# Attention and routed experts in one kernel: LayerNorm begins with one batch, the placing of tokens is cut in three, late parks move to GpSimd's queue

## The chip, the cores and the metric

One core of a Trainium2 chip. The metric is the device time of one execution in microseconds, the median of several runs; lower is better. The core has TensorE (matrix products), VectorE, ScalarE and GpSimd (elementwise work) and SyncE, which here only issues transfers. Each engine runs its own list of instructions in order, and they meet by semaphores. DMAs issued by SyncE or GpSimd run on 16 shared DMA engines.

## The reference

x is 16 batches of 512 tokens of 128 numbers. One transformer block, all in float32:

```python
xn = layernorm(x)                                  # mean and variance of each token, no weights
qkv = xn @ Wqkv.T + bqkv                           # 16 heads of 8
attn = softmax(q @ k.T / sqrt(8)) @ v              # inside each batch
g = softmax(xn @ gate_w + gate_b)                  # 8 experts
topk_vals, topk_idx = top_k(g, 2)
h = gelu(xn @ w1[e] + b1[e]); h = gelu(h @ w2[e] + b2[e]); y_e = h @ w3[e] + b3[e]
out = x + (attn @ Wo.T + bo) + sum over the two chosen e of g_e * y_e
```

## The kernel before

Tokens lie as TILES = 64 tiles of 128 tokens, CH = 4 tiles a batch. There are three stages.

**Run-up.** SyncE loads x and 14 constants. VectorE does LayerNorm in four groups of four batches: `statistics(i)`, then ScalarE's `deviation(i)` (square root), then `normalise(i)`, in place in `xn`. TensorE transposes each batch (`turn`), projects it (`q`, `k`, `v`) and makes the gates' logits. The order is written by hand in three lists, which TensorE and ScalarE both follow: `AHEAD_OF_MAX`, `BESIDE_MAX` (steps laid between the 64 tiles of batch 0's row maxima, spread by `due`) and `BEHIND_MAX`. ScalarE moves projections out of PSUM; those of batch 3 and up are parked in HBM (`park_qk`, `park_v`, on SyncE's queue) and come back one batch at a time. Some parking buffers lie in the ring `probs`, which the first exponentials overwrite, so ScalarE waits in batch 0 at unit 1 for the park of batch 14, at unit 3 for the row writes of batch 2 (whose source lies in the ring) and at unit 8 for the park of batch 15. GpSimd splits q and k of a batch into three bf16 parts (`split(g)`, eight operations); SyncE writes the parts as stacked rows to HBM (`write_rows`, six transfers of 384 KB) and reads them back by quads of heads (`read_rows`). GpSimd and VectorE choose the two experts of each token (`route`).

**Attention,** 16 units of four heads and 128 keys per batch. In unit (b, u) TensorE makes scores, ScalarE exponentials (L891), TensorE the product with v (L966), and in between TensorE and VectorE make the row maxima of a batch ahead (`max_stream`: L922 into psM and psX, L1213). At unit 12 `split_max` splits the finished maxima in three bf16 parts, and `max_turn` transposes them (L929). ScalarE copies half of the outputs at unit 8 of each batch (L903). In units 1 to 4 the output of batch b-1 is finished by `chain`: `out0` to `out3`, `att_turn`, `wo`. VectorE's step `wo` (L1264) adds x, the bias and the attention's result in place into `xn`; so it waits until that batch's rows of `xn` have been scattered (`scattered(b)`) and until GpSimd has made `xres` (`add_bias(b)`). TensorE's next maxima in that PSUM bank wait for it.

GpSimd's list during attention, in order within a unit: scatters whose unit has come, gathers, `combine`, then by unit

```python
if u == 2 and has_next(b):
    place_v(b + 1)
    if b == 0:
        place()
if u == 6 and has_qk(b):
    split(b + 3)
if u == UNITS // 2:
    add_bias(b)
```

`place` computes the slot of each token at its two experts (L606 to L633), the spare slots (L635 to L642) and the expert of each of 72 expert tiles (L644 to L650). `scatter(t)` writes a tile's normalised rows to its two slots in HBM by two indirect transfers (L659), due from unit `scatter_unit(t)`; 16 spares follow (L665). On SyncE, `write_rows(b + 3)` waits for `split(b + 3)`, with all of its later issues behind.

**Experts,** 72 tiles of 256 slots, between batches 6 and 7. SyncE loads rows and weights for it; ahead of the first stands `scattered_all`, at the start of batch 6 in its list. After it the attention of batches 7 to 15 goes on, while GpSimd gathers the experts' outputs and combines.

## Time and profile before

| | us |
|---|---|
| median of 3 runs | 1144.18 |
| lowest and highest | 1143.1, 1144.48 |
| profiled execution, its own time | 1147.02 |
| its span | 1144.8 |
| TensorE busy, share of the span | 1083.1, 95% |
| VectorE busy | 798.7, 70% |
| ScalarE busy | 712.4, 62% |
| GpSimd busy | 548.6, 48% |
| mean granted TensorE clock | 0.987 |

The span is the part of the execution that the profile covers. Busy shares are averages over stages that have different limits. Starts in rows are microseconds from the start of the span.

### The profile page before, as it was taken

To read this page: it belongs to the slowest core of one execution; us is meant where nothing else is said; L and a number is where in the kernel's file an instruction comes from. 1 tells how busy PE (TensorE), PEld (TensorE's weight loads), DVE (VectorE), ACT (ScalarE), POOL (GpSimd) and SP (SyncE) were. 2 spreads that over 40 slices of the span, in tenths; PEclk is the share of its full clock that TensorE was granted. 3 is DMA by queue.
4 is the path that set the end of the run, shared out by engine and by line. 5 is a ranking of instruction groups with operands and counts; after the bars stand their busy time and mean duration, and the time that the engine had idled before them with its cause. 6 is when DMAs were issued, how large, how long until landed. Compare 5 with 4: busy or idle time off the path is not lost.

```text
span 1144.8 us, 31526 instructions
## 1 busy us (share of the span) xinstructions
PE 1083.1 (95%) x12962; PEld 588.2 (51%) x12962; DVE 798.7 (70%) x1514; ACT 712.4 (62%) x943; POOL 548.6 (48%) x682
## 2 busy tenths in 40 slices
PE   3899995999999999999999999999999999999987
PEld 2533342444443444798989988644444444444432
DVE  7897893899999999322222222499999999999920
ACT  2634672677766777544444444676777777777686
POOL 2323587877878732000000000286786866865623
PEclk9999996999999999999999999999999999999999
DMA  5776516366374574888877777327547375374110
GB/s 170 245 264 199 167 26 205 105 204 197 83 236 150 148 226 120 244 237 234 227 231 237 234 223 235 114 71 218 165 126 216 90 221 175 90 206 110 44 39 19
DMA packets 134836, 193.20 MB, mean 169 GB/s; under 512 B 13718, under 2 KB 107766, under 8 KB 134646
## 3 DMA queue, kind: packets, MB, share of 16 engines
q1 hardware_dynamic: 125990, 173.35, 50.5%
q0 software_dynamic: 8704, 17.84, 5.4%
q8 instruction: 103, 1.69, 0.6%
q14 instruction: 39, 0.32, 0.1%
HBM read 118.69 MB, written 72.35 MB: 167 GB/s over the span
## 4 chain that ended last, share of the span: by engine, by line
PE 78%; DVE 9%; POOL 4%; DMA 3%; issue 2%; SPq 2%; ACT 2%; POOLq 0%; DVEq 0%; ACTq 0%
PE psV L966 17%; PE psS L922 16%; PE psM L922 13%; PE psS L1041 11%; PE psS L1054 6%; PE psS L1030 5%; PE psX L922 5%; DVE mx L1213 5%; DVE xn L1205 2%; PE psX L998 1%; PE psS L1022 1%; ACT probs L891 1%; SPq L398 1%; DVE stats L1186 1%; PE psX L1003 1%
## 5 line engine op out<-in xcount | busy, mean ns | idle before, releaser
L891 ACT ACTIVATE probs<-psS 128x1024 f32<-128x1024 f32 x512 | 501.3, 1022 | 198.4 <-PE psS L922 190.9
L1213 DVE TENSOR_REDUCE mx<-psM 128x1 f32<-128x512 f32 x772 | 503.9, 683 | 51.3 <-PE psM L922 42.7
L922 PE MATMUL psS<-qstack,kstack 75*32 75x512 bf16 x4096 | 317.0, 382 | 5.8 <-ACT probs L891 4.2
L922 PE MATMUL psM<-kstack,qstack 72*32 72x512 bf16 x3088 | 290.5, 384 | 6.8 <-DVE mx L1213 3.2
L689 POOL DMA_INDIRECT w_e<-slot_outs,slots x128 | 122.2, 954 | 342.5 <-ACT probs L891 312.2
L966 PE MATMUL psV<-probs,v_s 128*32 128x512 f32 x2048 | 270.0, 599 | 0.6 <-ACT probs L891 0.6
L922 PEld LDWEIGHTS psM<-kstack,qstack 72*32 72x32 bf16 x3088 | 84.6, 95 | 207.8 <-DVE mx L1213 154.5
L1213 DVE TENSOR_REDUCE mx<-psX 128x1 f32<-128x512 f32 x252 | 171.4, 680 | 5.4 <-PE psX L922 3.4
L922 PEld LDWEIGHTS psS<-qstack,kstack 75*32 75x32 bf16 x4096 | 109.9, 97 | 104.2 <-ACT probs L891 18.1
L1041 PE MATMUL psS<-h,w_e 128*128 128x256 f32 x576 | 148.0, 380 | 0.6 <-ACT h L823 0.6
L1276 DVE TENSOR_TENSOR ys<-psS,w_e 128x256 f32<-128x256 f32 x72 | 30.6, 425 | 159.5 <-PE psS L1054 159.5
L659 POOL DMA_INDIRECT slot_rows<-xn,slots x128 | 123.5, 965 | 37.6 <-issue 31.2
L828 ACT ACTIVATE h<-psS,w_e 128x256 f32<-128x256 f32 x144 | 68.3, 474 | 110.7 <-PE psS L1041 110.7
L922 PE MATMUL psX<-kstack,qstack 72*32 72x512 bf16 x1008 | 101.2, 384 | 14.9 <-DVE xn L1264 13.8
L1041 PEld LDWEIGHTS psS<-h,w_e 128*128 128x128 f32 x576 | 98.0, 190 | 8.5 <-ACT h L823 1.0
L966 PEld LDWEIGHTS psV<-probs,v_s 128*32 128x32 f32 x2048 | 66.4, 111 | 41.2 <-issue 2.0
L823 ACT ACTIVATE h<-psS,w_e 128x256 f32<-128x256 f32 x144 | 60.5, 471 | 27.9 <-PE psS L1030 27.9
L1054 PEld LDWEIGHTS psS<-w_e,h 128*128 128x128 f32 x576 | 75.6, 191 | 4.3 <-ACT h L828 0.5
L1054 PE MATMUL psS<-w_e,h 128*128 128x128 f32 x576 | 76.2, 275 | 0.3 <-ACT h L828 0.3
L1030 PE MATMUL psS<-xT,w_e 128*128 128x256 f32 x288 | 73.9, 379 | 0.0
L705 POOL TENSOR_SCALAR w_e<-w_e,gate 128x128 f32<-128x128 f32 x120 | 42.7, 376 | 57.7 <-ACT probs L891 32.2
L922 PEld LDWEIGHTS psX<-kstack,qstack 72*32 72x32 bf16 x1008 | 28.1, 95 | 75.9 <-DVE mx L1213 41.9
(179 smaller groups left out, 795.1 us busy)
## 6 DMA issues: line engine op xcount, KB each, us to landing
w_e<-in_wall SPq DMA_DIRECT2D x72, 578.0 KB, 4.0
stack_rows<-parts SPq DMA_DIRECT2D x90, 384.0 KB
qstack<-stack_rows SPq DMA_DIRECT2D x64, 288.0 KB
kstack<-stack_rows SPq DMA_DIRECT2D x64, 288.0 KB
xs<-slot_rows SPq DMA_DIRECT2D x72, 128.0 KB, 3.9
slot_outs<-ys SPq DMA_DIRECT2D x72, 128.0 KB, 4.0
qk_f<-qk_rows SPq DMA_DIRECT2D x13, 512.0 KB
xn<-in_x SPq DMA_DIRECT2D x8, 512.0 KB, 5.7
```

The costliest lines, as they stand in the source:

```text
L659: pool.indirect_dma_start(out=xs_d, out_offset=bass.IndirectOffsetOnAxis(ap=slots[:, k, t:t + 1], axis=0), in_=xn[:, t, :], in_offset=None ...
L689: pool.indirect_dma_start(out=gathered[g % 2][:, CH * k + c, :], out_offset=None, in_=ys_d, in_offset=bass.IndirectOffsetOnAxis(ap=slots[: ...
L705: pool.tensor_scalar(rows[:, c, :], rows[:, c, :], (gate1, gate2)[k][:, t:t + 1], 0.0, ALU.mult, ALU.add).then_inc(s_weigh, 1)
L823: act.activation(h1[:, c, :], psS[:, 0, c * SLOT:(c + 1) * SLOT], ACT.Gelu, bias=w_e[t % WBUFS][:, BIAT + c:BIAT + c + 1]).then_inc(s_h1, 1)
L828: act.activation(h2[:, c, :], psS[:, MID_BANKS[c], 0:SLOT], ACT.Gelu, bias=w_e[t % WBUFS][:, BIAT + 2 + c:BIAT + 3 + c]).then_inc(s_h2, 1)
L891: act.activation(probs[:, u % CH, 2 * half:2 * half + 2, :], psS[:, 2 * half:2 * half + 2, :], ACT.Exp, scale=SCALE).then_inc(s_exp, 1)
L922: mm = pe.matmul(dst[32 * n:32 * (n + 1), :], lhsT[:, 32 * n:32 * (n + 1)], rhs, start=True, stop=True, tile_position=(0, 32 * n))
L966: mm = pe.matmul(psV[32 * j:32 * (j + 1), :], v_s[par][:, kc, at:at + 32], probs[:, u % CH, j, :], start=(kc == 0 and not second), stop=(k ...
L1030: mm = pe.matmul(psS[:, 0, c * SLOT:(c + 1) * SLOT], w[:, c * P:(c + 1) * P], xT[t % 2][:, :], start=True, stop=True)
L1041: mm = pe.matmul(psS[:, MID_BANKS[c], 0:SLOT], w[:, at:at + P], h1[:, k, :], start=(k == 0), stop=(k == 1))
L1054: mm = pe.matmul(psS[:, 2, c * P:(c + 1) * P], h2[:, k, c * P:(c + 1) * P], w[:, at:at + D], start=(k == 0), stop=(k == 1))
L1213: dve.reduce_max(mx[:, i % CH, col:col + 1], max_banks[max_bank(g, i)], AX.X).then_inc(s_mx, 1)
```

## The change

LayerNorm goes in five groups, of batches 0, 1 to 3, 4 to 7, 8 to 11 and 12 to 15, and signals each batch. Batch 0's x is loaded first, then the six constants of the projections with a semaphore of their own, then the rest. A square root on one column ahead of everything loads ScalarE's table. Batch 13's projections go beside batch 0's maxima. Parks of batches 13 to 15 are issued by GpSimd behind `split(2)`, with a semaphore each, and not by SyncE behind `write_rows(2)`. `place` is three functions: slots at batch 0 unit 2, spares at batch 1 unit 10, experts' tiles at batch 2 unit 10. Scatters spread over 79 units instead of 76. `split_max` uses tensor_tensor operations, and the sign goes into the rows of ones, now -1.

```diff
@@ names, semaphores, lists @@
-        LN_GROUPS = 4
+        LN_BATCHES = (0, 1, 4, 8, 12, NB)
+        LN_GROUPS = len(LN_BATCHES) - 1
+        def group_tiles(i):
+            return CH * LN_BATCHES[i], CH * LN_BATCHES[i + 1]
-        CONSTANTS = 16 * 14
+        LATE = 13
+        s_late_qk = [sem(f"s_late_qk{i}") for i in range(NB - LATE)]
+        s_late_v = [sem(f"s_late_v{i}") for i in range(NB - LATE)]
+        s_first = sem("s_first")
+        FIRST_CONSTANTS, CONSTANTS = 16 * 6, 16 * 8
-        BESIDE_MAX = BESIDE_MAX + sum([project(g) for g in range(6, 13)], [])
-        BEHIND_MAX = sum([project(g) for g in range(13, NB)], [])
+        BESIDE_MAX = BESIDE_MAX + sum([project(g) for g in range(6, 14)], [])
+        BEHIND_MAX = sum([project(g) for g in range(14, NB)], [])
+        def qk_parked(eng, g):
+            if g < LATE:
+                eng.wait_ge(s_park_qk[g % 3], 16 * (g // 3))
+            else:
+                eng.wait_ge(s_late_qk[g - LATE], 16)
         def scatter_unit(t):
-            return 8 + 76 * t // TILES
+            return 8 + 79 * t // TILES
         def spare_unit(k):
-            return 84 + k // 2
+            return 87 + k // 2
@@ SyncE @@
+            load_x(0, 1, 0)
+            for dst, src in ((ident_s[:, :], ident), (wq_s[:, :], wq), (bq_s[:, :], bq), (wk_s[:, :], wk),
+                             (bk_s[:, :], bk), (wv_s[:, :], wv)):
+                sp.dma_start(dst, src).then_inc(s_first, 16)
+            load_x(1, 2, 1)
+            load_x(2, 4, 1)
...
             write_rows(2, 1, 0, first_parts[2])
-            for g in range(13, NB):
-                park_qk(g)
-                park_v(g)
@@ GpSimd @@
-            pool.memset(mT[0:32, :], 1.0).then_inc(s_kones, 1)
+            pool.memset(mT[0:32, :], -1.0).then_inc(s_kones, 1)
...
-            pool.wait_ge(s_xn, LN_GROUPS)
+            pool.wait_ge(s_xn, NB)
...
             split(2, first_f[2], first_parts[2])
+            for g in range(LATE, NB):
+                pool.wait_ge(s_qf, g + 1)
+                pool.wait_ge(s_kf, g + 1)
+                pool.dma_start(qk_d[g], qk_out[g % 3].rearrange("p s t -> p (s t)")).then_inc(s_late_qk[g - LATE], 16)
+                pool.wait_ge(s_v_f, g + 1)
+                pool.dma_start(v_d[g], v_outs[(g - 1) % 3]).then_inc(s_late_v[g - LATE], 16)
...
                         if b == 0:
-                            place()
+                            place_slots()
...
+                    if (b, u) == (1, 10):
+                        place_spares()
+                    if (b, u) == (2, 10):
+                        place_tiles()
@@ ScalarE @@
-            act.wait_ge(s_const, CONSTANTS)
+            act.wait_ge(s_gpad, 2)
+            act.activation(warm[:, :], gw_s[:, NE:NE + 1], ACT.Sqrt)
             deviation(0)
+            act.wait_ge(s_first, FIRST_CONSTANTS)
...
-                        act.wait_ge(s_park_qk[2], 16 * 4)
+                        qk_parked(act, 14)
@@ TensorE @@
-                    if g % 4 == 0:
-                        pe.wait_ge(s_xn, g // 4 + 1)
+                    pe.wait_ge(s_xn, g + 1)
...
-                max_tiles(1, BEHIND_TILES * n // 7, BEHIND_TILES * (n + 1) // 7)
+                max_tiles(1, BEHIND_TILES * n // 4, BEHIND_TILES * (n + 1) // 4)
@@ VectorE @@
-                dve.tensor_scalar(part[0], mx[:, :, :], -1.0, None, ALU.mult).then_inc(s_mp, 1)
+                dve.tensor_tensor(part[0], mx[:, :, :], mx[:, :, :], ALU.max).then_inc(s_mp, 1)
...
-                dve.scalar_tensor_tensor(out=mr[:, :, :], in0=mx[:, :, :], scalar=-1.0, in1=part[0], op0=ALU.mult,
-                                         op1=ALU.subtract).then_inc(s_mp, 1)
+                dve.tensor_tensor(mr[:, :, :], mx[:, :, :], part[0], ALU.subtract).then_inc(s_mp, 1)
...
-                dve.tensor_copy(part[1], mr[:, :, :]).then_inc(s_mp, 1)
+                dve.tensor_tensor(part[1], mr[:, :, :], mr[:, :, :], ALU.max).then_inc(s_mp, 1)
...
             statistics(0)
             normalise(0)
+            statistics(1)
+            normalise(1)
             dve.wait_ge(s_const, CONSTANTS)
```

## Rows read from the trace of the kernel before

**Rows 1.** The page: granted TensorE clock in 40 slices, tenths

```profile
PEclk9999996999999999999999999999999999999999
```

**Rows 2.** Windows: stretch, length, busy time of each engine, granted clock, DMA share, GB/s

```profile
60.00:99.00 39.00, 35.74 (x283) 14.66 (x282) 38.06 (x66) 14.10 (x21) 10.64 (x12) 1.00 0.72 244
...
107.00:119.30 12.30, 10.46 (x115) 3.97 (x113) 9.34 (x15) 4.52 (x6) 0.00 (x0) 1.00 0.94 338
...
176.00:191.30 15.30, 1.52 (x33) 0.58 (x25) 0.92 (x3) 1.94 (x2) 12.07 (x13) 0.65 0.96 296
191.30:204.80 13.50, 13.49 (x108) 4.92 (x112) 7.62 (x13) 4.10 (x4) 10.58 (x12) 0.51 0.33 101
```

**Rows 3.** Timeline of ScalarE: the middle copy of batches 0, 1, 2, 4, 5

```profile
140.24 0.60 ACT L903 ACTIVATE ot<-psV 128x512 f32<-128x512 f32 x1
...
207.26 0.60 ACT L903 ACTIVATE ot<-psV 128x512 f32<-128x512 f32 x1
...
253.54 0.60 ACT L903 ACTIVATE ot<-psV 128x512 f32<-128x512 f32 x1
...
345.38 0.60 ACT L903 ACTIVATE ot<-psV 128x512 f32<-128x512 f32 x1
...
394.72 0.60 ACT L903 ACTIVATE ot<-psV 128x512 f32<-128x512 f32 x1
```

**Rows 4.** Timeline of the start: start, duration, engine, operation [idle before, releaser]

```profile
5.92 3.19 DVE L1186 BATCH_NORM_STATS2 stats<-xn 128x6 f32<-128x128 f32 x16 [4.51 <-DMA xn<-in_x]
...
11.99 0.25 DVE L1203 RECIPROCAL small<-small 128x16 f32<-128x16 f32 x1 [1.77 <-ACT small L806]
12.28 4.19 DVE L1205 TENSOR_SCALAR xn<-xn,small 128x128 f32<-128x128 f32 x16
...
24.33 1.16 POOL L563 TENSOR_TENSOR parts<-qk_r,parts 128x512 bf16<-128x512 f32 x1
24.38 1.15 DVE L1193 TENSOR_TENSOR small<-stats 128x16 f32<-128x16 f32 x1
...
46.66 0.27 DVE L1338 TENSOR_REDUCE spare_j<-xs 128x1 f32<-128x128 f32 x1
```

**Rows 5.** Timeline ahead of batch 0's second exponentials

```profile
105.13 1.16 POOL L563 TENSOR_TENSOR probs<-qk_r,probs 128x512 bf16<-128x512 f32 x1
...
106.52 5.50 SPq L398 DMA_DIRECT2D stack_rows<-probs  x6
...
114.32 1.15 SPq L406 DMA_DIRECT2D qk_rows<-probs  x1
...
119.32 3.77 ACT L891 ACTIVATE probs<-psS 128x1024 f32<-128x1024 f32 x4 [4.79 <-DMA qk_rows<-probs]
...
124.56 1.29 POOL L678 TENSOR_TENSOR v_s<-v_f,bv_s 128x512 f32<-128x512 f32 x1 [18.27 <-DMA v_f<-v_rows]
```

**Rows 6.** Timeline of GpSimd: `place`, split 3, scatters of batch 0

```profile
139.72 0.20 POOL L618 TENSOR_SCALAR xT<-xT 128x8 f32<-128x8 f32 x1 [1.87 <-issue]
...
151.28 0.29 POOL L636 TENSOR_TENSOR xT<-xT 128x8 f32<-128x8 f32 x1
...
158.65 1.15 POOL L647 TENSOR_SCALAR w_e<-iota_s,xT 128x72 f32<-128x72 f32 x2
...
165.78 0.62 POOL L556 TENSOR_SCALAR parts<-qk_f 128x512 bf16<-128x512 f32 x1
...
174.11 1.19 POOL L659 DMA_INDIRECT slot_rows<-xn,slots  x1 [0.29 <-POOL parts L563]
...
184.39 0.96 POOL L659 DMA_INDIRECT slot_rows<-xn,slots  x1 [0.30 <-issue]
```

**Rows 7.** Timeline of VectorE: batch 0's addition into xn

```profile
190.47 0.69 DVE L1264 TENSOR_TENSOR xn<-psX,xres 128x512 f32<-128x512 f32 x1 [14.38 <-DMA slot_rows<-xn,slots]
```

**Rows 8.** Timeline of VectorE: one operation of batch 4's `split_max`

```profile
355.44 1.99 DVE L1224 CAST mparts<-mr 128x64 bf16<-128x64 f32 x1
```

**Rows 9.** Waits of the whole kernel: total us, times, longest

```profile
PE psX L929 <- DVE mparts L1226: 4.9, 6, 1.6
```

More of the change, by code:

```diff
@@ L64, in build_block_kernel @@
         prio_s, iota_s = sb("prio_s", [P, NE]), sb("iota_s", [P, ETILES])
+        warm = sb("warm", [P, 1])
         stats, small = sb("stats", [P, TILES, 6]), sb("small", [P, 6, TILES])
@@ L366, in _, with load_x @@
         def _(sp):
-            for dst, src in ((xn[:, 0:2 * CH, :].rearrange("p (b c) d -> p b (c d)", c=CH), x_v[0:2]),
-                             (xn[:, 2 * CH:4 * CH, :].rearrange("p (b c) d -> p b (c d)", c=CH), x_v[2:4])):
-                sp.dma_start(dst, src.rearrange("b p k -> p b k")).then_inc(s_x[0], 16)
-            for dst, src in ((ident_s[:, :], ident), (wq_s[:, :], wq), (wk_s[:, :], wk), (wv_s[:, :], wv),
-                             (wo_s[:, :], wo), (bq_s[:, :], bq), (bk_s[:, :], bk),
-                             (bv_s[:, :], bv.partition_broadcast(P)), (bo_s[:, :], bo.partition_broadcast(P)),
+            def load_x(first, last, group):
+                sp.dma_start(xn[:, CH * first:CH * last, :].rearrange("p (b c) d -> p b (c d)", c=CH),
+                             x_v[first:last].rearrange("b p k -> p b k")).then_inc(s_x[group], 16)
+            load_x(0, 1, 0)
[4 more added lines that the diff above has]
+            load_x(2, 4, 1)
+            for dst, src in ((wo_s[:, :], wo), (bv_s[:, :], bv.partition_broadcast(P)), (bo_s[:, :], bo.partition_broadcast(P)),
                              (gw_s[:, 0:NE], gate_w), (gb_s[:, :], gate_b.partition_broadcast(P)),
@@ L599, in route, with place_slots @@
                 pool.tensor_tensor(pair_b, picks[0], picks[1], ALU.add).then_inc(s_pick, 1)
-            def place():
+            def place_slots():
                 in_tile, total, tmp = wide[0], wide[1], wide[1]
@@ L1086, in run_up @@
                 elif kind == "gates":
+                    pe.wait_ge(s_const, CONSTANTS)
                     pe.wait_ge(s_gx, 4 * g + 4)
@@ L1330, in _ @@
             dve.memset(ones_b, 1.0).then_inc(s_cst, 1)
-            statistics(1)
-            for i in range(1, LN_GROUPS):
+            statistics(2)
+            for i in range(2, LN_GROUPS):
                 if i + 1 < LN_GROUPS:
```

39 lines of the change are left out of this document (23 added, 16 removed).

## The prediction

> **What bounds the kernel now.** I read the page first. Its row of granted clock has one hole, in the seventh of 40 slices [rows 1], though GpSimd is busy for only half of the span. So I asked for busy time by stage [rows 2], then for the one ScalarE copy that every batch makes in its middle, as a pacemaker [rows 3]. Undisturbed batches are (345.38 - 253.54) / 2 = 45.9 us apart: there TensorE is full, and nothing in this change shortens it. Two intervals are longer: batch 0 to batch 1 takes 67.0, which is 21.1 over, and batch 4 to batch 5 takes 49.3, which is 3.4 over. The third place to look at is the run-up ahead of batch 0's first exponentials.
>
> The 21.1: VectorE reaches the addition L1264 of batch 0 14.4 us before it can run, because the eight indirect writes of batch 0's rows have not landed [rows 7]. TensorE waits behind it for the PSUM bank: 1.5 us busy in 15.3. Then it works 13.5 us at 0.51 of the clock, its lower level of 1.2 GHz, and gets about 7 us less done [rows 2]. GpSimd made the writes late: it ran all of `place` (slots, spares, experts' tiles) and the split of batch 3 ahead of the first of them [rows 6].
>
> **The change, part by part.** Times without a label are before's.
>
> *Start.* A LayerNorm group of 16 tiles costs VectorE 4.3 us of statistics and small operations (5.9 to 10.2), and 4.2 of normalising [rows 4]. With one batch first, x lands at some 4.3 (an estimate: a quarter of the bytes that landed by 5.9), four tiles take 2.1 + 1.3, and the 1.77 us wait behind the table load goes to the warm-up. First transposes: 8 instead of 16.7. But the sum must be followed on VectorE, which does all five groups before it reads the logits at 46.7: the total of tiles is the same, one group more costs about 1.5 (small operations and a handshake), batches 1 to 3 land only near 9.3, behind six constants, and VectorE stands about 1.3 for them. Against that it starts 1.6 earlier and saves the 1.5 of the table load; GpSimd's first split now falls on 12 tiles of normalising, not 16, which I put at 1 us less. Gain 1.0, bounds -1 and 2.5. Splitting the signal per batch costs nothing: TensorE is ahead of VectorE by the end of this stage either way.
>
> *One more projection beside the maxima, two behind.* From 60 to 99 VectorE is busy 38.1 of 39.0 and TensorE 35.7 [rows 2]. Three more projection steps fit the 3.3 us that TensorE has left almost exactly, so they cost between 0 and 3; I take 0.5. Behind the maxima three steps go, and first scores come about 2.5 us sooner. That is no gain by itself, as the next part ends later.
>
> *Late parks on GpSimd's queue.* Split 2 ends at 106.3 [rows 5]. Now SyncE issues six row writes (5.5 us), then the parks; batch 14's park, which frees the ring blocks of unit 1, lands at 119.3 after 4.8 us of ScalarE idle. In the new order the six parks go from GpSimd, idle there for 18 us, in parallel. Price of one: the row that is nearest is the indirect write, 0.96 plus 0.30 [rows 6]; bounds 0.5 and 3. The third is out by 110 and lands near 114 to 115. Then unit 3 waits for the row writes. All of this is 4.6 MB, and the 16 engines moved 338 GB/s in that window [rows 2]: no order lets everything land before about 119.5. Unit 3 ran at about 124.0, after the four exponentials of units 1 and 2 and a gap. That is some 4.5 us at that point, of which 0.5 is the net of the two parts above. VectorE's own chain of batch 0, 56 tiles at 0.6 (38.1 us for 66 instructions [rows 2]), begins 3 us sooner and loses its stop of 2.2, which agrees. Batch 0's gain: 5.0, bounds 2 and 7.
>
> *`place` in three parts.* SyncE's load of batch 1's v is no longer behind six parks, but it shares the same full engines; I let it land at 121 to 122.5 instead of 124.5 [rows 5]. GpSimd starts the slots 2.5 earlier, and its wait of 1.9 for VectorE's tile count mostly goes [rows 6]. The slots end at 151.3 now, so at 147 then. Spares (7.4) and experts' tiles (7.1) are taken out [rows 6]. The chain from the end of `place` to the landing is 165.8 to 190.5, 24.7 us, with the same traffic: 147 + 24.7 = 171.7. VectorE wants it at 190.47 - 14.38 = 176.1, minus 5.0: 171.1. So the stall is nearly exactly closed. I leave 1.5 for what remains, a short stop and some low clock; bounds 0 and 7. Gain 21.1 - 1.5 = 19.6.
>
> What is late next: 14.5 us of `place` come back onto GpSimd at batch 1 unit 10 and batch 2 unit 10. With the new spread a batch has 13 tiles of two writes at 1.27 (32.9), one split (8.3), one v and one bias (2.9): 43.5 after overlaps, against 45.9. So GpSimd gains back 2.4 per batch and runs without a pause. Adding up from 147, batch 3's bias is done at 304; its addition on VectorE comes 35.9 after the middle copy (176.1 - 140.2), so in new time it is due at 140.2 - 5 + 3 x 45.9 + 35.9 = 308.8. Margin 5. In batch 2 it is 10, in batch 4 it is 7. SyncE waits for split 6 for about 18 us, with the last row loads of batch 5 behind; they land near 313 and are wanted at 316. The last spares leave near 406; SyncE stands at the gate of the expert stage until about 409, holding batch 8's first row loads and the experts' loads. The expert stage begins on TensorE near 432. Cost 0 with these margins.
>
> *The maxima's split in tensor_tensor form.* In the interval that is 3.4 too long a cast took 1.99 instead of 0.2, across an indirect write and a GpSimd addition [rows 8]. TensorE's whole idle time behind these four operations is 4.9 us, six times [rows 9]. Does the new form escape? Only in part: at 24.38 a VectorE TENSOR_TENSOR on 16 elements took 1.15, just as long as the GpSimd TENSOR_TENSOR that began at 24.33 [rows 4]. A GpSimd addition will hold the new form as well, and in batch 1 GpSimd's split 4 now falls on it. I take 3.4 back, lose 1.0 in batch 1 and gain 0.6 elsewhere: 3.0, bounds 0 and 6.8.
>
> A rule speaks against this part. The Trainium skill, "SBUF — State Buffer", section "Who interferes with whom", says that a VectorE instruction with two SBUF inputs contends with a GpSimd instruction that reads SBUF, and that tensor_tensor has no two-port mode. By it the indirect write lets the new form pass and the addition doesn't; the row at 24.38 agrees with the second half.
>
> Sum: 5.0 + 19.6 + 3.0 = 27.6. The profiled execution took 1147.0 for a span of 1144.8; it would take 1119.4. The median of the runs shown is 1144.2, 2.8 less than the profiled one, so **1116.6**.
>
> **Rivals.**
> 1. *GpSimd's chain stays late.* Its start hangs on one load in a burst that fills the engines. If that load still lands at 124.5, or each park holds GpSimd 3 us, the writes land 3 to 5 us after they are wanted. TensorE idles as long and falls to the lower clock for some us more, as at 191.3. Cost 5 to 8: 1120 to 1125. For it: 107 to 119.3 is at 0.94 DMA share. Against: that load no longer waits for the some 6 us in which SyncE issued the parks. Chance 0.17.
> 2. *The three-part place comes back as a wait.* The bias of batch 3 or SyncE's row loads miss their point by a few us, once or twice: 3 to 8 us, 1119 to 1125. For it: margins of 3 and 5 us on a path of 150 us. Chance 0.12.
> 3. *The start gives more.* Row writes land before 118 and the new form never waits: 5.0 becomes 7 and 3.0 becomes 6, the remainder is 0, so 1110 to 1112. Chance 0.12.
> 4. *Slower than before.* Same place as rival 2, but GpSimd doesn't recover: if a scatter costs 1.5 instead of 1.27, a batch asks 49.5 us of GpSimd. Every addition L1264 from batch 2 on then waits for its bias, 3.6 us per batch plus the backlog at the gate and the low clock at each. It decides only from a lag 30 us above mine, since it must eat all 27.6: 1145 to 1150. Against it: the pitch is 1.27 from 174.11 to 184.39 with the bias taken out [rows 6]. Chance 0.02.
>
> **How the numbers follow.** Forecast 0.57 (its own range 1113 to 1119.5); rivals as above. Rivals 1 and 2 reach to 1125, rival 3 to 1110. The range is 1110.5 to 1125. Within 0.2% (2.3 us, about what a measurement of this kernel can tell) would need two rivals together: 0.02. Faster 0.96, slower 0.02.
>
> **What would show it.** Middle copy of batch 0 near 135 and of batch 1 near 182; granted clock without the hole; L1264 of batch 0 waiting under 2 us for slot_rows; ScalarE's first long wait behind stack_rows, not qk_rows; first transposes near 8 but the first maximum only 1 us sooner; batch 4 to 5 at 45.9. Wrong if batch 1's copy is past 187, if GpSimd's bias appears as releaser of L1264 in batches 3 to 5, or if the interval into the expert stage is longer than now.

## The result and the profile after

| | before | after |
|---|---|---|
| median of 10 runs, us | 1144.33 | 1137.97 |
| lowest and highest, us | 1142.47, 1149.44 | 1134.82, 1141.34 |
| profiled execution, span, us | 1144.8 | 1135.0 |
| middle copies of batches 0, 1, 2, us | 140.24, 207.26, 253.54 | 145.34, 192.33, 239.69 |
| middle copies of batches 5, 6, 15, us | 394.72, 440.61, 1120.36 | 377.48, 430.19, 1110.31 |

The changed kernel takes 0.9929 of the time before (95% interval 0.9905 to 0.9953), 8.1 us less by this ratio and 6.4 less by the medians. The forecast was 27.6 less. The direction was right, the size three to four times too large, and 1138.0 lies outside the range of 1110.5 to 1125.

By the middle copies, the last one comes 10.1 us sooner. Batch 0 lost 5.1, the interval from batch 0 to 1 gave 20.0, batch 1 to 2 lost 1.1, batch 4 to 5 gave 3.4 and batch 5 to 6 lost 6.8; the rest lost 0.3.

In the page, the hole of [rows 1] is gone:

```profile
PEclk9899999999999899999999999999999999999999
```

The second and the fourteenth digit are 8 now: two new places at a lower clock. The timelines show where the rest of the 27.6 went. First VectorE at batch 0's addition, which answers to [rows 7]:

```profile
181.96 0.69 DVE L1306 TENSOR_TENSOR xn<-psX,xres 128x512 f32<-128x512 f32 x1 [0.76 <-DMA slot_rows<-xn,slots]
```

It waits 0.76 us in place of 14.38, and the interval from batch 0 to 1 is 47.0 in place of 67.0. This is the main part of the change, and it worked. Next, ScalarE: the rows that answer to [rows 3] and to the fourth of [rows 5].

```profile
119.81 3.77 ACT L933 ACTIVATE probs<-psS 128x1024 f32<-128x1024 f32 x4 [2.27 <-DMA qk_rows<-probs]
...
128.66 1.94 ACT L933 ACTIVATE probs<-psS 128x1024 f32<-128x1024 f32 x2 [5.09 <-DMA stack_rows<-probs]
...
145.34 0.60 ACT L945 ACTIVATE ot<-psV 128x512 f32<-128x512 f32 x1
...
377.48 0.60 ACT L945 ACTIVATE ot<-psV 128x512 f32<-128x512 f32 x1
...
430.19 0.60 ACT L945 ACTIVATE ot<-psV 128x512 f32<-128x512 f32 x1
```

Batch 0's middle copy is 5.1 us later than before, not 5.0 sooner. It hangs on the landing of batch 2's row writes (the wait of 5.09). And batch 5 to batch 6 takes 52.7, where the kernel before took 45.9; its long interval, batch 4 to 5, is 45.9 now. The windows of the run-up, columns as in [rows 2]:

```profile
48.00:52.00 4.00, 3.61 (x22) 1.84 (x23) 2.27 (x11) 1.20 (x2) 3.43 (x4) 0.62 0.27 110
52.00:56.00 4.00, 4.00 (x24) 1.76 (x26) 1.91 (x3) 1.20 (x2) 3.65 (x4) 0.52 0.00 0
...
66.00:105.00 39.00, 35.98 (x270) 14.48 (x270) 36.13 (x60) 14.86 (x23) 11.11 (x12) 1.00 0.64 203
...
120.00:130.00 10.00, 7.03 (x108) 2.23 (x104) 7.65 (x13) 4.91 (x6) 0.00 (x0) 1.00 0.92 305
130.00:145.00 15.00, 15.00 (x208) 5.46 (x200) 12.49 (x23) 10.03 (x11) 12.33 (x17) 0.89 0.30 90
```

From 48 to 56 the clock is at its lower level for most of the time, in the middle of the first maxima. GpSimd and SyncE in the run-up, answering to [rows 5] (GpSimd's rows first, then SyncE's):

```profile
102.44 1.27 POOL L625 TENSOR_TENSOR xs<-w_e 128x512 bf16<-128x512 f32 x1 [5.06 <-DVE w_e L1355]
...
110.58 1.15 POOL L589 TENSOR_TENSOR probs<-qk_r,probs 128x512 bf16<-128x512 f32 x1
...
112.05 0.77 POOL L791 DMA_DIRECT2D qk_rows<-w_e  x1 [0.31 <-POOL probs L589]
...
130.84 1.27 POOL L708 TENSOR_TENSOR v_s<-v_f,bv_s 128x512 f32<-128x512 f32 x1 [14.88 <-DMA v_f<-v_rows]
...
155.74 0.25 POOL L659 TENSOR_SCALAR slots<-ys 128x64 uint32<-128x64 f32 x1
...
111.97 6.82 SPq L427 DMA_DIRECT2D stack_rows<-probs  x6
...
121.69 1.15 SPq L510 DMA_DIRECT2D v_f<-v_rows  x1
```

Split 2 ends at 111.7, before at 106.3 [rows 5], because the routing ahead of it in GpSimd's queue is late: its last operation starts at 102.44, before at 96.92. The six row writes have landed 16.9 us after the split's end, at 128.6. Before it was 9.8 us, at 116.1 (both by the completion signals in the traces), and ScalarE did not wait for them at all. Its unit 3 then waited for TensorE alone:

```profile
123.99 1.95 ACT L891 ACTIVATE probs<-psS 128x1024 f32<-128x1024 f32 x2 [0.89 <-PE psS L922]
```

The parks are cheap to issue, 0.77 us for the first. But batch 1's v lands at 130.7, before at 124.4, and the slots end at 156.0 where the forecast had 147.

### The profile page after: what moved, and what is told of

The parts are those of the page before. It is cut to its first block, busy times and chain, and to the rows that moved or that the text cites. A ratio compares the mean times of both kernels' runs of the same rounds, so it can differ in the third digit from the quotient of the medians.

```text
span 1135.0 us, 31553 instructions
## 1 busy us (share of the span) xinstructions
PE 1087.2 (96%) x12962; PEld 591.8 (52%) x12962; DVE 803.0 (71%) x1522; ACT 712.8 (63%) x945; POOL 552.8 (49%) x688
## 4 chain that ended last, share of the span: by engine, by line
PE 80%; DVE 9%; POOL 3%; DMA 3%; issue 2%; ACT 2%; SPq 1%; POOLq 0%; ACTq 0%; DVEq 0%
PE psV L1008 17%; PE psS L964 16%; PE psM L964 13%; PE psS L1083 11%; PE psS L1096 6%; PE psX L964 5%; PE psS L1072 5%; DVE mx L1256 4%; DVE xn L1247 2%; PE psX L1040 1%; PE psS L1064 1%; ACT probs L933 1%; DMA stack_rows<-probs 1%; DVE stats L1228 1%; SPq L427 1%
## 5 line engine op out<-in xcount | busy, mean ns | idle before, releaser
L964 PEld LDWEIGHTS psS<-qstack,kstack 75*32 75x32 bf16 x4096 | 110.7, 97 | 103.2 <-ACT probs L933 19.3
L1083 PE MATMUL psS<-h,w_e 128*128 128x256 f32 x576 | 148.0, 380 | 0.6 <-ACT h L863 0.6
L689 POOL DMA_INDIRECT slot_rows<-xn,slots x128 | 123.8, 967 | 37.5 <-issue 31.4
L1311 DVE COPY xT<-psS 128x256 f32<-128x256 f32 x72 | 30.6, 425 | 49.2 <-PE psS L1064 49.1
```

What stands on the lines that cost most here:

```text
L689: pool.indirect_dma_start(out=xs_d, out_offset=bass.IndirectOffsetOnAxis(ap=slots[:, k, t:t + 1], axis=0), in_=xn[:, t, :], in_offset=None ...
L964: mm = pe.matmul(dst[32 * n:32 * (n + 1), :], lhsT[:, 32 * n:32 * (n + 1)], rhs, start=True, stop=True, tile_position=(0, 32 * n))
L1083: mm = pe.matmul(psS[:, MID_BANKS[c], 0:SLOT], w[:, at:at + P], h1[:, k, :], start=(k == 0), stop=(k == 1))
```

## The experiments

Each group was timed beside the kernel before, which took 1144.2 us beside e1 to e4, 1145.3 beside e5 to e8, 1146.4 beside e9 to e12 and 1147.5 beside e13 to e16. So medians compare within a group, and between groups only the ratios do. The intervals are 0.2 to 0.4% to either side (2.6 to 4.5 us), so the times tell few of these kernels apart. The traces' middle copies tell where time went, but one trace is one execution, and the executions of one kernel lie 3 to 15 us apart. The profiled one was the fastest of its kernel in e12 and e16 and the slowest in e3 and e9. Columns: batch to batch, from the middle copies. "b15" is the last middle copy.

| kernel | median us | ratio to before (95%) | b0 at | b0-b1 | b1-b2 | b5-b6 | b15 at |
|---|---|---|---|---|---|---|---|
| before | | 1 | 140.2 | 67.0 | 46.3 | 45.9 | 1120.4 |
| after | 1138.0 | 0.9929 (0.9905-0.9953) | 145.3 | 47.0 | 47.4 | 52.7 | 1110.3 |
| e1 after, old split of maxima | 1133.6 | 0.9905 (0.9882-0.9928) | 146.1 | 46.6 | 46.3 | 47.1 | 1105.6 |
| e2 before + `place` in three | 1128.9 | 0.9868 (0.9843-0.9894) | 140.3 | 46.8 | 46.3 | 47.0 | 1101.1 |
| e3 after, old start | 1133.4 | 0.9901 (0.9879-0.9923) | 145.7 | 46.6 | 47.3 | 49.2 | 1108.6 |
| e4 after, parks on SyncE | 1138.0 | 0.9940 (0.9917-0.9964) | 148.0 | 47.4 | 47.4 | 51.1 | 1113.4 |
| e5 after, project 6 ahead | 1136.7 | 0.9932 (0.9905-0.9959) | 151.3 | 46.6 | 47.3 | 49.4 | 1113.5 |
| e6 after, project 13 behind | 1137.9 | 0.9931 (0.9905-0.9958) | 142.8 | 47.7 | 47.3 | 49.3 | 1107.3 |
| e7 after, signals per group | 1135.7 | 0.9921 (0.9898-0.9944) | 146.2 | 47.1 | 47.6 | 48.1 | 1109.2 |
| e8 after, split 2 in the gaps | 1138.9 | 0.9956 (0.9929-0.9983) | 148.7 | 46.6 | 47.4 | 47.9 | 1110.7 |
| e9 e2 + parks on GpSimd | 1130.7 | 0.9867 (0.9832-0.9902) | 138.1 | 54.0 | 46.3 | 47.1 | 1107.3 |
| e10 e2 + tensor_tensor split | 1131.5 | 0.9871 (0.9834-0.9908) | 140.2 | 47.4 | 47.4 | 51.2 | 1105.3 |
| e11 e9 + split 2 in the gaps | 1134.4 | 0.9894 (0.9857-0.9931) | 147.6 | 46.6 | 46.3 | 46.9 | 1109.1 |
| e12 e2 + start | 1132.5 | 0.9890 (0.9851-0.9929) | 140.8 | 46.6 | 46.4 | 47.1 | 1101.8 |
| e13 e9 + slots first | 1128.6 | 0.9853 (0.9822-0.9885) | 138.2 | 47.2 | 49.2 | 47.6 | 1101.2 |
| e14 e2 + slots first | 1133.9 | 0.9889 (0.9862-0.9916) | 142.1 | 47.2 | 47.8 | 49.2 | 1107.6 |
| e15 after + filler | 1133.1 | 0.9880 (0.9845-0.9915) | 144.3 | 47.4 | 47.4 | 48.1 | 1106.4 |
| e16 e13 + start | 1132.7 | 0.9876 (0.9849-0.9903) | 140.9 | 47.2 | 49.3 | 47.6 | 1103.0 |

**e1: the split of the maxima, undone.**

```
-dve.tensor_tensor(part[0], mx, mx, ALU.max)        # and the two others
+dve.tensor_scalar(part[0], mx, -1.0, None, ALU.mult)
-pool.memset(mT[0:32, :], -1.0)
+pool.memset(mT[0:32, :], 1.0)
```

> The changed kernel with one part undone: the maxima are split in the old form (tensor_scalar by -1, scalar_tensor_tensor, tensor_copy, and the k stacks' ones back to +1). Theory A (the tensor_tensor form is held up by GpSimd's additions, in batch 0's run-up, batch 1 and batch 5): this kernel is 4 to 8 us faster than the changed one, with batch 5 to 6 back from 52.7 us to 46 to 49, batch 0 to 1 at 46, and batch 0 itself about 1 us sooner. Rival (the place in time of GpSimd's work decides, not the form): within 2 us of the changed kernel, one interval of batches 4 to 6 again 3 us or more over 45.9.

Faster by 4.4 us in the medians, by 2.7 in the ratios, whose intervals overlap, and by 4.8 at b15. So theory A's 4 to 8 us is not shown by the times, but b1-b2 and b5-b6 fell to 46.3 and 47.1 as it had it. Batch 0 was not sooner. VectorE and GpSimd in the changed kernel's batch 5:

```profile
387.06 0.83 DVE L1262 TENSOR_TENSOR mparts<-mx 128x64 bf16<-128x64 f32 x1
387.93 0.23 DVE L1264 TENSOR_TENSOR mr<-mx,mparts 128x64 f32<-128x64 f32 x1
388.19 0.51 DVE L1266 TENSOR_TENSOR mparts<-mr 128x64 bf16<-128x64 f32 x1
388.73 1.21 DVE L1268 TENSOR_TENSOR mparts<-mr,mparts 128x64 bf16<-128x64 f32 x1
...
388.71 1.15 POOL L589 TENSOR_TENSOR parts<-qk_r,parts 128x512 bf16<-128x512 f32 x1
```

An operation of 128 x 64 that takes 0.22 us alone takes 1.21 when GpSimd's addition began 0.02 us ahead of it. In the run-up the same: 1.21 at 106.47 beside GpSimd's at 106.45; in e1 VectorE's and GpSimd's both start at 107.00, and VectorE's takes 0.23. The old form isn't free of it: in e1's batch 5 its SCALAR_TENSOR_TENSOR took 1.15 and its last operation 0.54. The sum over the kernel, changed kernel and then e1, answering to [rows 9]:

```profile
PE psX L971 <- DVE mparts L1268: 8.1, 8, 1.8
```
```profile
PE psX L971 <- DVE mparts L1269: 3.9, 7, 1.0
```

**e2: `place` in three parts, alone** (the kernel before with `place_slots`, `place_spares`, `place_tiles` and the later spread of the scatters).

```
-                            place()
+                            place_slots()
+                    if (b, u) == (1, 10): place_spares()
+                    if (b, u) == (2, 10): place_tiles()
```

> The kernel before with one part done alone: place in three parts, with the later spread of the scatters. Theory A (this part gave all it was forecast to, and the other parts lost 10 us in the run-up): batch 0's middle copy stays at 140.2, batch 1's comes near 187, and the kernel takes 1124 to 1128, some 18 us less than before and 10 to 13 us less than the changed kernel. Rival (the slots end 2.5 us or more later than in the changed kernel, whose GpSimd no longer waited for SyncE, so a stall of 3 to 6 us stays at batch 0's addition): 1128 to 1133.

As theory A had it, 0.9 us above its range: 0.9868 (0.9843 to 0.9894), b15 19.3 us sooner, the span 18.0 shorter (1126.8). This one part alone is faster than all parts together, by 7 us in the ratios, whose intervals are apart, and by 9 in the medians. And its batch 4 to 5 takes 45.9 with the old form of `split_max`: the stall of [rows 8] went with `place` and not with the form.

One thing got worse. From batch 6's middle copy (418.2) to batch 7's, across the expert stage, it takes 319.0 us, before and in the changed kernel 316.7. TensorE waits there for a row load of batch 8 that SyncE could not issue until its gate had opened, at 412.0:

```profile
428.99 0.40 PE L930 MATMUL psM<-kstack,qstack 72*32 72x512 bf16 x4 [1.92 <-DMA kstack<-stack_rows]
```

It is so in e12 as well (319.8). In the changed kernel batch 6 comes 12 us later, at 430.2, and the wait doesn't show.

**e3: the start, undone** (with it all constants first and the old order of the run-up; the signals per batch stay).

```
-LN_BATCHES = (0, 1, 4, 8, 12, NB)
+LN_BATCHES = (0, 4, 8, 12, NB)
-act.activation(warm[:, :], gw_s[:, NE:NE + 1], ACT.Sqrt)
```

> The changed kernel with one part undone: LayerNorm in four groups of 16 tiles, all constants ahead of TensorE and ScalarE, no warm-up of the square root, the old order of the run-up. Theory A (the early start makes TensorE arrive early at the first maximum, idle 2.5 us and then work at 1.2 GHz for some 8 us): the clock from 48 to 56 is 1.00, second logits come 3 us sooner, the first maximum turn near 104.8, batch 0's middle copy near 142.3, and the kernel is 2 to 4 us faster than the changed one. Rival (the low clock is covered, because VectorE bounds the stretch anyway): within 1 us.

The median is 4.5 us less (3.2 by the ratios, whose intervals overlap), but b0 didn't move (145.7). Theory A's account of batch 0 was not tested by this edit: TensorE still idled 1.98 us ahead of the first maximum, since the signals per batch stayed, and the clock fell here too (0.50 from 52 to 56). What the trace shows gained came later, b5-b6 among it.

**e4: the late parks back on SyncE, behind the row writes.**

```
 write_rows(2, 1, 0, first_parts[2])
+for g in range(LATE, NB):   # waits as before, on SyncE; the loop on GpSimd goes
+    sp.dma_start(qk_d[g], ...).then_inc(s_late_qk[g - LATE], 16)
+    sp.dma_start(v_d[g], ...).then_inc(s_late_v[g - LATE], 16)
```

> The changed kernel with one part undone: the six late parks are issued by SyncE behind the row writes, with semaphores of their own as in the changed kernel. Theory A (the engines of the DMA are full from 108 to 130, so the parks from GpSimd only took the row writes' share): row writes land 3 to 5 us sooner, near 124, batch 14's park some 5 us later, near 125, so units 1 to 3 start at about the same time, batch 0's middle copy within 1.5 us of 145.3, and the kernel within 2 us of the changed one. Rival (as the prediction had it, parks in parallel gain 4.5): middle copy near 150 and 3 to 6 us slower.

The medians are equal, and the middle copy is 2.6 us later (148.0), between the two theories. Batch 14's park landed at 124.8, as theory A said, and the row writes at 121.5, even sooner than its 124. That is 9.2 us after the end of split 2, where it was 16.9 with the parks from GpSimd. So the parks from GpSimd do take the row writes' share of the DMA engines. With them behind the writes, ScalarE waits for the park instead, and after that wait TensorE works at 0.50 from 125 to 130 and holds up unit 3:

```profile
124.89 1.94 ACT L933 ACTIVATE probs<-psS 128x1024 f32<-128x1024 f32 x2 [6.19 <-DMA qk_rows<-probs]
...
131.88 1.94 ACT L933 ACTIVATE probs<-psS 128x1024 f32<-128x1024 f32 x2 [2.51 <-PE psS L964]
```

**e5 to e8, sent together, ask what holds batch 0.**

```
e5 -  quads_of("turn", 8, 12) + project(5)
e5 +  quads_of("turn", 8, 12) + project(5) + project(6)
e6 -  BESIDE_MAX + sum([project(g) for g in range(6, 14)], [])
e6 +  BESIDE_MAX + sum([project(g) for g in range(6, 13)], [])
e7 -  pe.wait_ge(s_xn, g + 1)
e7 +  pe.wait_ge(s_xn, 4 * (g // 4) + 4 if g else 1)
e8 +  split(2, first_f[2], first_parts[2], (k,))   # in route(), one side per k
e8    write_rows(2, ...) moved ahead of write_max(0, 0)
```

> The changed kernel with batch 6's projections moved ahead of the first maximum, into the 2.5 us that TensorE idles there. Theory B (the idle time throws TensorE to 1.2 GHz, and the first maxima then come 3 us late; batch 0's middle copy is set by the landing of the row writes, and these by the end of the routing on VectorE): the gap is under 1 us, the clock from 48 to 56 is 1.00, second logits near 60, the routing's last GpSimd operation near 98, row writes land near 125, middle copy near 141.5, and the kernel is 3 to 5 us faster than the changed one. Rival (VectorE or the DMA engines set it): under 1 us.

A miss for both theories: b0 at 151.3. ScalarE could not store batch 6's q, since its buffer was not parked yet, and TensorE did nothing from 52 to 56:

```profile
54.02 0.69 ACT L892 ACTIVATE ot<-psS,bq_s 128x512 f32<-128x512 f32 x1 [6.95 <-DMA qk_rows<-ot]
```

> The changed kernel with batch 13's projections behind the maxima again, as before. Theory B (three more steps for TensorE beside the maxima cost 2.3 us there, since TensorE and VectorE take turns and neither hides the other's work): the routing's last GpSimd operation comes 2 to 3 us sooner than in the changed kernel, near 100, row writes land near 126.5, middle copy near 143. Rival (as the prediction had it, they cost 0.5): under 1 us sooner.

Theory B: middle copy at 142.8, 2.5 us sooner. The routing's last operation came only 1.0 sooner, at 101.4, since the clock was low for longer here (0.56, 0.50 and 0.66 from 48 to 60). But from VectorE's second logits (64.01) to that operation it took 37.4 us, in the changed kernel 39.7: the 2.3 of theory B. In the medians nothing shows.

> The changed kernel with one detail undone: TensorE's turns wait for the whole LayerNorm group again, not for the batch. Theory B (these finer signals are what brings TensorE to the first maximum 2 us early, where it idles and loses its clock): ScalarE's last copy ahead of the maxima comes near 48 in place of 45.9, the idle time ahead of the first maximum is under 1.2 us, the clock from 48 to 56 stays at 1.00, middle copy near 142. Rival (the early arrival comes from the constants and the one-batch group): no difference.

Half a hit. The idle time ahead of the first maximum was 0.61 us and the clock stayed at 1.00 from 44 to 60, so it is the signals per batch that bring TensorE there early. But the LayerNorm's last groups came 3.9 us later (VectorE's logits at 51.73 in place of 47.85), since `deviation` stands in ScalarE's queue behind copies that now waited. b0 146.2: nothing won.

> The changed kernel with GpSimd's split of batch 2 put into the two gaps of the routing (4.1 and 5.1 us, one side in each), and its six row writes issued by SyncE ahead of the first row of maxima. Theory B (batch 0's middle copy hangs on the landing of these row writes, 16.7 us after GpSimd's split ends; the routing stands ahead of that split): split ends near 103 in place of 111.7, the writes fill DMA engines that were idle from 105 to 112, land near 120, and the middle copy comes near 138, 6 to 8 us sooner than in the changed kernel; the kernel takes 1130 to 1133. Rival (batch 0 is set by TensorE's own work after the maximum's turn): under 2 us sooner.

A miss. The split ended at 102.0, the row writes went out from 102.25, and no unit waited for them. But the maxima's rows, issued behind them, took until 114.8 (SyncE), and TensorE stood until 120 and then worked at 0.50 (ScalarE):

```profile
102.25 5.02 SPq L427 DMA_DIRECT2D stack_rows<-probs  x6
107.88 0.90 SPq L452 DMA_DIRECT2D max_rows<-mT  x1
114.83 0.26 SPq L457 DMA_DIRECT2D qstack<-max_rows  x1
...
120.82 1.02 ACT L934 ACTIVATE probs<-psS 128x1024 f32<-128x1024 f32 x1 [6.59 <-PE psS L965]
```

**e9: parks on GpSimd, added to e2.**

```
-for g in range(13, NB): park_qk(g); park_v(g)      # SyncE
+for g in range(LATE, NB):                          # GpSimd, behind split 2
+    pool.dma_start(qk_d[g], ...); pool.dma_start(v_d[g], ...)
```

> The kernel before with two parts done: place in three parts, and the six late parks issued by GpSimd behind the split of batch 2, with semaphores of their own. Start, projections and the old form of the split stay. Theory C (in full DMA engines an earlier park only moves the row writes back, so parks from GpSimd are worth 0 to 2 us at batch 0): middle copy of batch 0 at 138.5 to 140.5, kernel 1126 to 1129. Rival (as the prediction had it, the parks' part is worth the 4.5 us of unit 3): middle copy near 136, kernel near 1124.5.

Middle copy 138.1, so the parks are worth 2.1 us there, near theory C. Unit 1 opened 3.2 us sooner than in e2 (119.35), but unit 3 had to wait for the row writes and gained only 1.1 (124.02 in e2):

```profile
116.18 2.13 ACT L926 ACTIVATE probs<-psS 128x1024 f32<-128x1024 f32 x2 [0.85 <-DMA qk_rows<-probs]
...
122.93 2.86 ACT L926 ACTIVATE probs<-psS 128x1024 f32<-128x1024 f32 x3 [1.75 <-DMA stack_rows<-probs]
```

Neither theory had what follows: b0-b1 takes 54.0 in this trace. VectorE's tile count in unit 7, then ScalarE behind TensorE:

```profile
138.19 1.21 DVE L1355 TENSOR_SCALAR xT<-xT 128x8 int32<-128x8 f32 x1 [1.23 <-POOL xT L632]
...
142.92 1.02 ACT L926 ACTIVATE probs<-psS 128x1024 f32<-128x1024 f32 x1 [4.18 <-PE psS L957]
```
```profile
138.00:142.00 4.00, 0.77 (x12) 0.29 (x12) 3.74 (x6) 0.74 (x2) 3.45 (x7) 0.91 0.10 24
142.00:146.00 4.00, 4.00 (x40) 1.31 (x32) 3.12 (x5) 2.05 (x2) 3.29 (x9) 0.50 0.00 0
```

Before, GpSimd waited 1.87 us for VectorE there [rows 6]. Now VectorE waits for GpSimd's counting sum, which began only when batch 1's v had landed, at 127.5, 2.4 us later than in e2 (125.2). The count's three small operations took 2.5 us beside GpSimd's, TensorE stood, and the clock fell. How often this happens is not shown: the trace is of the slowest of six executions (1134.1), and the median of 1130.7 has the ratio of e2.

**e10: the tensor_tensor split, added to e2** (the diff of e1 the other way round).

> The kernel before with two parts done: place in three parts, and the split of the maxima in tensor_tensor form. Theory C (the new form is held longer by GpSimd's operations than the old one): 3 to 6 us slower than place alone, 1132 to 1135, with batch 1 to 2 at 47.3 in place of 46.3 and batch 5 to 6 at 49 or more in place of 47.0. Rival (as the prediction had it, the form gains 3.0): 1126 or less, batch 5 to 6 at 46.

b15 is 4.2 us later than in e2, with 47.4 and 51.2 at the two places named; the ratios, 0.9871 and 0.9868, don't separate them. Over all traces the pattern holds: b5-b6 is 49.7 on average in the nine kernels with the new form and 47.5 in the eight others with `place` in three, and b1-b2 is 47.3 to 47.6 against 46.3 or 46.4 (the three with slots first aside).

**e11: split 2 in the gaps, on e9** (e8's two edits).

> The kernel of place and parks above with GpSimd's split of batch 2 in the two gaps of the routing, and its row writes issued by SyncE ahead of the maxima's rows. Theory C (batch 0 hangs on the landing of the row writes; here, unlike in the changed kernel, three projections still lie between the maximum's turn and the first scores, so a later landing of the maxima's rows is covered): split ends near 98, row writes land near 112, batch 14's park near 116, ScalarE waits for neither for over 3 us, middle copy of batch 0 at 133 to 136, kernel 1121 to 1125. Rival (the bytes decide, not their order: the maxima's rows land behind the row writes and hold TensorE back, as in the run with the changed kernel): middle copy at 140 or later, no faster than place alone.

The rival held. The split ended at 96.1, the row writes went out from 100.65 and had landed at 113.3, but the maxima's rows behind them could be read back only at 113.5, and TensorE kept ScalarE waiting 7.8 us. b0 at 147.6. The order of the bytes chose which unit waits; it gave nothing back here.

**e12: the start, added to e2** (e3's diff the other way round, with the signals per batch).

> The kernel before with two parts done: place in three parts, and the start (LayerNorm with one batch first, constants for projections first, warm-up, signals per batch). Theory C (the start brings TensorE early to the first maximum, where it idles, falls to 1.2 GHz and loses 3 us): second logits near 63 in place of 59.5, the routing's last GpSimd operation near 100 in place of 97.2, middle copy near 143, 2 to 4 us slower than place alone. Rival (the start is worth nothing either way, as undoing it in the changed kernel left batch 0's middle copy where it was): within 1 us of place alone, middle copy near 140.5.

In its trace the rival: b0 at 140.8, b15 0.7 later. TensorE idled 2.50 us ahead of the first maximum, exactly as long as in the changed kernel, but the clock stayed at 1.00. This trace is of the fastest execution (1129.4), and the others reach to 1137.4. The median is 2.5 us above e2's by the ratios, whose intervals overlap, so theory C is neither shown nor refuted by the times.

**e13 to e16: the order of the slots and v, and a filler.**

```
e13, e14, e16  -  place_v(b + 1); if b == 0: place_slots()
e13, e14, e16  +  if b == 0: place_slots(); place_v(b + 1)
e13, e14, e16  -  if (b, u) == (0, 7): count_tiles()
e13, e14, e16  +  if (b, u) == (0, 4): count_tiles()
e15  +  for n in range(3):   # ahead of the first maximum
e15  +      pe.matmul(psX[:, :], wq_s[:, :], turned[5], start=True, stop=True)
```

> The kernel of place and parks above, with GpSimd computing the slots ahead of batch 1's v, not behind it, and VectorE's tile count in unit 4 in place of 7. Theory D (the 7.2 us lost between batch 0 and 1 come from the wait of VectorE's tile count on a counting sum that began only when the load of v had landed): VectorE's tile count waits under 0.3 us, batch 0 to 1 takes 46 to 47, middle copy of batch 0 stays near 138.1, the kernel takes 1125 to 1128, 2 us less than place alone. Rival (the counting sum comes late for another reason, or the low clock has another one): batch 0 to 1 stays above 50, kernel at 1130 or more.

Theory D for the wait: the tile count waits for nothing, b0-b1 is 47.2. The count itself:

```profile
128.11 0.16 DVE L1355 TENSOR_SCALAR xT<-xT 128x8 int32<-128x8 f32 x1
```

Two edits were made together, so which of them removed the wait is open; theory D had both. 1128.6, ratio 0.9853 (0.9822 to 0.9885): the lowest ratio of all, below the kernel before and, the intervals being apart, the changed kernel, but not told apart from `place` alone. Of the 2.1 us at b0 nothing is left at b15, since b1-b2 is 49.2: an operation of the old `split_max` took 2.00 at 195.25, across GpSimd's bias and an indirect write. The stall moves with GpSimd's timing.

> The kernel of place alone (parks on SyncE), with the slots ahead of batch 1's v and the tile count in unit 4. Theory D (there neither wait was on the path, 1.9 us of GpSimd for the count aside): middle copies within 1 us of place alone at every batch, scatters begin at their pace, the addition of batch 0 no longer waits its 0.6, kernel within 2 us of place alone. Rival (the earlier end of the slots frees GpSimd and thins its queue in batches 1 to 5): 2 us or more faster than place alone.

A miss in the trace: b0 at 142.1, b15 6.5 us later than in e2. By the ratios the kernel is 2.4 us slower than e2, and the intervals overlap. ScalarE waited 4.82 us for batch 14's park, in e2 4.56; behind it the clock fell to 0.50 from 122 to 125 here and stayed at 1.00 in e2. The rest of the 6.5 isn't explained.

> The changed kernel with three more fp32 matmuls of 512 columns, of no use to the result, between the last projection and the first maximum, where TensorE idles 2.5 us. Theory B (the idle time throws the clock to 1.2 GHz, and the first maxima then come 3 us late): clock 1.00 from 48 to 60, second logits near 60 in place of 62.7, the routing's last GpSimd operation near 99.5 in place of 102.4, middle copy of batch 0 near 142.5 in place of 145.3, kernel 1 to 3 us faster than the changed one. Rival (the clock falls anyhow, or the maxima are VectorE's to pace): second logits at 62 or later.

The clock is at 1.00 from 44 to 60, second logits at 60.82 (62.73 without), the routing's last operation at 100.5, b0 1.0 sooner. The windows, in this kernel:

```profile
48.00:52.00 4.00, 4.00 (x27) 1.89 (x26) 3.32 (x15) 1.18 (x2) 3.38 (x4) 1.00 0.78 298
52.00:56.00 4.00, 3.40 (x35) 1.27 (x37) 2.53 (x4) 1.80 (x4) 3.42 (x5) 1.00 0.04 17
```

It fits theory B. From first to second logits it takes 11.9 us, in the changed kernel 14.9, and 1.1 of these 3.0 are lost again as the first logits come 1.1 later (48.94). The ratio is 0.0049 lower than the changed kernel's, 5.6 us, but the intervals overlap. And e12, without the filler, kept its clock too; one trace can't say that the filler did it here. All traces together say more, below.

> The changed kernel with the split of the maxima in its old form, batch 13's projections behind the maxima again, the slots ahead of batch 1's v and the tile count in unit 4: it differs from the run with slots first by the start alone. Theory D (the start is worth nothing, and costs 2 to 3 us in those executions in which the clock falls at 48): between 0 and 3 us slower than slots first, middle copy of batch 0 at 138 to 141. Rival (the start does give the 1.0 of the forecast): 1 us faster than slots first.

b0 2.6 later than in e13, second logits at 62.7, clock 0.60 and 0.55 from 48 to 56, b15 1.8 later: theory D in the trace, where the rival's gain isn't to be seen. The median is 4.1 us more, above theory D's 3, the ratio 2.6, inside it; the intervals overlap.

## Why the prediction was wrong, by its own steps

*What bounds the kernel.* Right: three places outside TensorE's own 45.9 us, and the stall behind `slot_rows` the largest.

*`place` in three parts, forecast 19.6.* Right where it was worked out: from batch 0 to 1 the gain is 20.0 in the changed kernel and 20.2 in e2. Over the whole kernel it is 19.3 in the trace of e2 and 15.1 by its ratio (12.1 to 18.0), a little under the forecast. Its working was less good. The slots end at 151 in e2, not 147, since GpSimd still waits 1.3 us for the tile count and v lands at 125.0, and from the beginning of split 3 (151.4) to the landing it takes 25.3 us (forecast 24.7). The two errors were covered because the addition came 5 us later than in the forecast. Rival 4 didn't come: GpSimd's bias never releases the addition in e2, and the intervals from batch 1 to 5 are 46.3, 46.2, 45.9 and 45.9. Rival 2 came once, at the expert stage: "Cost 0 with these margins" was wrong there. The gate opened at 412 in e2, not at 409, and the interval into the stage, one of the forecast's own signs of being wrong, is 2.3 us longer. The changed kernel doesn't show it, since its batch 6 is late.

*Batch 0, forecast 5.0 sooner, came 5.1 later: the step that failed.* All three of its parts missed. The traces take the run-up apart in four lengths, in us. The first is TensorE's idle time ahead of the first maximum, the next two lie between VectorE's first logits, its second logits and the routing's last GpSimd operation, and the last is from the end of split 2 to the landing of its row writes:

| kernel | idle | clock from 48, from 52 | logits 1 to 2 | to the routing's end | split 2 to rows landed | unit 3 at, released by |
|---|---|---|---|---|---|---|
| before | 0.29 | 1.00, 1.00 | 11.9 | 37.4 | 9.8 | 124.0, TensorE |
| after | 2.50 | 0.62, 0.52 | 14.9 | 39.7 | 16.9 | 128.7, row writes |
| e2 | 0.25 | 1.00, 1.00 | 11.9 | 37.4 | 9.6 | 124.0, TensorE |
| e3 | 1.98 | 0.72, 0.50 | 14.6 | 39.7 | 17.0 | 127.7, row writes |
| e4 | 2.50 | 0.67, 0.50 | 14.8 | 39.7 | 9.2 | 131.9, TensorE |
| e6 | 2.51 | 0.56, 0.50 | 15.9 | 37.4 | 16.1 | 126.8, row writes |
| e7 | 0.61 | 1.00, 1.00 | 11.9 | 39.7 | 16.9 | 129.6, row writes |
| e9 | 0.62 | 1.00, 1.00 | 11.9 | 37.4 | 15.8 | 122.9, row writes |
| e12 | 2.50 | 1.00, 1.00 | 11.9 | 37.4 | 9.2 | 124.6, TensorE |
| e15 | none | 1.00, 1.00 | 11.9 | 39.7 | 16.5 | 126.3, row writes |
| e16 | 2.50 | 0.60, 0.55 | 14.9 | 37.4 | 15.9 | 125.4, row writes |

TensorE at the first maximum of the changed kernel:

```profile
48.39 0.40 PE L964 MATMUL psM<-kstack,qstack 72*32 72x512 bf16 x4 [2.50 <-DVE w_e L1333]
```

- Start, forecast 1.0 gained: 3.2 lost by the second logits. The first logits come 0.2 us later than before: LayerNorm on VectorE ends at 46.87, before at 46.66 [rows 4]. The fewer tiles under GpSimd's first split saved nothing (12 tiles took 5.7 us), and the group's deviation waited 1.80 behind ScalarE's copies. "Splitting the signal per batch costs nothing" missed that TensorE, once ahead, stands 2.50 us before the first maximum. The low clock behind it costs 3.0 us up to the second logits. In the eight traces with an idle time of 1.98 to 2.51 there the clock fell in seven (not in e12). In the ten with 0.65 or less it was at 1.00 from 48 to 52, and it fell behind that in e5 alone, where TensorE did nothing from 52 to 56.
- One more projection beside the maxima, forecast 0.5 lost: 2.3, in every trace. From the second logits to the routing's end it takes 39.7 us (39.8 in e8) in the seven kernels with the added projection beside the maxima, and 37.4 or 37.5 in the eleven without one. From 66 to 105 VectorE is busy 36.1 of 39.0 us and TensorE 36.0. The forecast laid the steps into TensorE's free time; neither unit is full, and yet each step lengthens the stretch.
- Late parks on GpSimd's queue, forecast 4.0 of the 4.5 at unit 3: 1.1 there in e9 against e2, 2.1 at the middle copy. Issuing a park was cheaper than forecast (0.54 to 0.77 us), and in e9 batch 14's park had landed by 116.1 (forecast 114 to 115). But before, the row writes had the DMA engines first, landed 9.8 us after the split and held nobody up. With the parks beside them they land 15.8 to 17.0 us after it, in all ten kernels that have that order (e8 and e11 aside), against 9.2 to 9.9 in the six with the parks behind. The forecast gave unit 3 the time at which all 4.6 MB could have landed, 119.5, counted from the old end of the split. In e9 the rows landed at 122.9, and in the changed kernel the split itself ends 5.4 us later. So unit 1 opens early and unit 3 then waits, 1.75 us in e9 and 5.09 in the changed kernel.
- Together: the split ends 5.4 us later (0.2, 3.0 and 2.3 from above, 0.1 back), unit 3 follows it 0.8 sooner (16.9 behind it, before 17.7), and from there to the middle copy it takes 0.4 more (16.7, before 16.2; in e9, where the clock stays at 1.00 up to 138, it is 15.2). That is the 5.1.

*The split in tensor_tensor form, forecast 3.0 gained: 4.2 and 4.8 lost in the traces (e10 against e2, e1's edit the other way), and nothing told apart in the times.* The 3.4 came back with `place`, as e2 shows with the old form. The 1.0 lost in batch 1 came as forecast (47.4 against 46.3), and batch 5 loses 1 to 6 more, 2.2 on average, in the changed kernel with the low clock behind it (0.74 from 383 to 403). The rule of the Trainium skill, "SBUF — State Buffer", section "Who interferes with whom", that was set against this part, is borne out by the rows at 388.71 and 388.73. The forecast weighed it for one batch and not for sixteen.

*Rival 1* was the nearest, in kind: GpSimd's chain was late, its load landing at 130.7. In the changed kernel a late batch 0 hides it. What such a chain can cost when batch 0 is earlier, the trace of e9 shows: 7.2 us in that one execution, at a place that no rival named. "Its wait of 1.9 for VectorE's tile count mostly goes" should have read: goes through zero and turns round.

## What to carry to other kernels

When one part of a change moves an engine ahead, look at every handshake from which the trace shows it has been waiting a little (1.87 us here): that is the margin after which the other side waits, on the critical engine. Follow a transfer's landing from what releases its issue. When the DMA engines are full, ask which transfer the critical engine waits for last, and what a second queue would put beside it: here the parks went out sooner, and the row writes landed 6 to 7 us later for it. A stall of a small operation beside another engine's long one is a matter of phase, so undo it only if the new form is short in the worst phase; and time each part of a bundled change by itself, since here one part alone beat the bundle by 7 us in the ratios.

## What the runs showed of the hardware

- A VectorE tensor_tensor of 128 x 64 with both inputs in SBUF took 1.21 us where GpSimd's 1.15 us addition had begun 0.02 us ahead, and 0.23 where both began together. The old form's scalar_tensor_tensor took 2.00 across a GpSimd addition and an indirect write.
- After equal idle times TensorE's granted clock did not always do the same: 2.50 us idle were followed by 0.62 and 0.52 (changed kernel) and by 1.00 (e12); 4.82 by 0.50 (e14), 4.56 by 1.00 (e2). The Trainium skill, "TensorE: Matmul & The Clock Gate", section "What's actually happening", says that the activity is looked at in a window that runs free of the kernel, so that the point of a change depends on where in it the work lies; the traces agree in so far as equal gaps had unequal outcomes.
- Six row writes of 384 KB had landed 9.2 to 9.9 us after the end of the split where SyncE issued the parks behind them (six kernels), and 15.8 to 17.0 us after it where GpSimd issued the parks at the same time (ten kernels). The DMA engines moved 318 GB/s in the one case (e2, 106.8 to 116.2) and 319 in the other (e9, 107 to 123), so the second queue took from the first and added nothing. SyncE's issuing of the six took 5.2 us in e2 and 7.7 in e9.
- A small write issued behind 2.4 MB of row writes, with parks beside them, took 7 us to land (107.88 to 114.83 in e8), and 1.6 us when ahead of them (108.78 to 110.37 in the changed kernel).
